# Five staging buffers for the first fifteen blocks of layer 1's weight sums, in a two-layer recurrent network

**Profiler page.** One profiled execution on the slowest core, in us unless ns is written; L12 is line 12 of the kernel. 1 busy time (PEld: TensorE's weight loads), 2 busy tenths in 40 slices (PEclk: granted clock), 3 DMA queues, 4 the chain that ended last, 5 costly groups with the idle time before them and its releaser, 6 DMA issues.

```text
span 1066.5 us, 11892 instructions; the slowest of 8 cores (1056.6 to 1066.5 us)
## 1 busy us (share of the span) xinstructions
PE 830.6 (78%) x3974; PEld 386.6 (36%) x3974; DVE 691.5 (65%) x1174; ACT 649.2 (61%) x829; POOL 95.0 (9%) x118
## 2 busy tenths in 40 slices
PE   2465669999688588768899999989999996467770
PEld 1432224443244233323354444435444442333220
DVE  5658669635565467776732589884238889539994
ACT  5778859756397475565477455457744455545651
POOL 0045200101100000100200001110000111000000
PEclk9999889999799899988999999999999999559785
DMA  8992189596766254776600044462003445202222
GB/s 256 343 339 87 60 247 324 165 303 224 204 218 210 94 143 98 150 122 122 109 20 1 1 30 44 48 64 54 1 1 19 43 59 60 30 1 12 28 21 20
DMA packets 31611, 116.61 MB, mean 109 GB/s; under 512 B 4352, under 2 KB 4608, under 8 KB 30272
## 3 DMA queue, kind: packets, MB, share of 16 engines
q1 hardware_dynamic: 21536, 88.58, 26.3%
q0 software_dynamic: 10016, 27.27, 20.2%
HBM read 98.01 MB, written 17.83 MB: 109 GB/s over the span
## 4 chain that ended last, share of the span: by engine, by line
PE 35%; issue 24%; ACT 15%; DVE 14%; DMA 8%; SPq 2%; POOL 1%; DVEq 0%; ACTq 0%; POOLq 0%
PE ps L362 15%; PE ps L398 12%; DMA stage<-l1p 4%; PE ps L460 3%; DMA stage<-w2p 3%; DMA w1f<-w1p 2%; ACT hq L896 2%; ACT stage L890 2%; ACT L917 2%; DVE l_c L675 1%; DVE l_c L710 1%; ACT absdump L825 1%; DVE l1q L640 1%; PE ps L372 1%; DVE l_ha L701 1%
## 5 line engine op out<-in xcount | busy, mean ns | idle before, releaser
L398 PE MATMUL ps<-xslot,l1q 128*128 128x512 bf16 x1024 | 252.2, 410 | 37.3 <-ACT l_gt L1024 18.6
L362 PE MATMUL ps<-xslot,w1q 128*128 128x512 bf16 x1024 | 244.8, 395 | 16.2 <-DVE w1q L635 8.4
L398 PEld LDWEIGHTS ps<-xslot,l1q 128*128 128x128 fp8e4 x1024 | 104.3, 104 | 180.3 <-issue 81.4
L372 PE MATMUL ps<-hq,w2q 128*128 128x512 bf16 x768 | 169.7, 379 | 0.0
L362 PEld LDWEIGHTS ps<-xslot,w1q 128*128 128x128 fp8e4 x1024 | 100.3, 101 | 138.3 <-issue 44.2
L896 ACT ACTIVATE hq<-ps,vp 128x512 bf16<-128x512 f32 x128 | 87.5, 693 | 75.8 <-PE ps L362 75.5
L372 PEld LDWEIGHTS ps<-hq,w2q 128*128 128x128 fp8e4 x768 | 75.2, 98 | 90.6
L1015 ACT ACTIVATE l_al<-l_al 128x512 f32<-128x512 f32 x32 | 20.2, 630 | 121.8 <-DVE l_al L682 121.8
L644 DVE TENSOR_REDUCE absc<-stage 128x1 f32<-128x1024 f32 x56 | 67.6, 1212 | 39.5 <-DMA stage<-l1p 29.3
L890 ACT ACTIVATE stage<-stage,scl 128x1024 int32<-128x1024 f32 x64 | 71.1, 1141 | 30.2 <-DMA stage<-w2p 17.7
L1058 POOL DMA_DIRECT2D outT<-l_c x32 | 28.2, 881 | 628.2 <-DVE l_c L714 628.2
(11 more groups left out here) (170 smaller groups left out, 1271.2 us busy)
## 6 DMA issues: line engine op xcount, KB each, us to landing
stage<-l1p SPq DMA_DIRECT2D x61, 512.0 KB, 5.0
stage<-w2p SPq DMA_DIRECT2D x58, 512.0 KB, 6.5
w1f<-w1p SPq DMA_DIRECT2D x8, 2048.0 KB, 40.0
outT<-l_c POOLq DMA_DIRECT2D x33, 256.0 KB, 6.8
xtile<-x SPq DMA_DIRECT2D x16, 512.0 KB, 14.4
xring<-xT POOLq DMA_DIRECT2D x27, 256.0 KB, 4.4
outT<-xring POOLq DMA_DIRECT2D x27, 256.0 KB, 6.1
xnspill<-xslot POOLq DMA_DIRECT2D x1, 1024.0 KB, 6.1
```

Of the source, the lines that this page charges most:

```text
L362: m = e.matmul(bank(b), w1q[p][:, c * 128:(c + 1) * 128], X[g][:, c, :], start=(c == 0), stop=(c == DC - 1))
L372: m = e.matmul(bank(b), w2q[j][:, c * 128:(c + 1) * 128], hq[j][:], start=(j == 0), stop=(j == J - 1))
L398: m = e.matmul(bank(w), l1q[4 * c + w][:, d * 128:(d + 1) * 128], src[:, d, :], start=(d == 0), stop=(d == DC - 1))
```

**Timings so far.**

- time, median of 3 runs: 1070.54 us (1065.59 to 1120.19)
- the profiled execution: its time, its span: 1068.05 us, 1066.5 us
- spans of the 8 cores: 1056.6 to 1066.5 us
- PE, DVE, ACT busy: 830.6, 691.5, 649.2 us (78%, 65%, 61%)
- DMA: 116.61 MB, mean 109 GB/s
- chain that ended last: PE 35%, issue 24%, ACT 15%, DVE 14%, DMA 8%
- sum of a block on VectorE (L644): 56 of 1212 ns, 39.5 us idle before them, 29.3 us of it ended by a load of `l1p`
- load of a block of `l1p`: 61 of 512 KB, 5.0 us from issue to landing (median)

**Task.**

```python
xn = layernorm(x)
s = attn0(xn)                                   # time shift, k, v, scan, output
g = silu(gelu(xn @ tern(W1).T + b1) @ tern(W2).T + b2)
x = x + s * g
xn = layernorm(x)
dt  = clip(softplus(bitlinear(xn, W_dt, b_dt)), 0.001, 1)   # 8-bit activations,
b_t, c_t = bitlinear(xn, W_x, b_x)                          # ternary weights,
s = linear_scan(dt, b_t) * tanh(c_t)                        # scale mean(abs(W))
g = silu(xn @ (tern(W_f) * scale).T)
x = x + s * g
```

**Patch.** Two staging buffers are added, in the two halves of the slot of the parked tile. The first fifteen of the 32 blocks go through five buffers (0, 1, 2, 8, 9) in turn, the others through three as before. A load into a new buffer waits, the first time, until the parked tile is in DRAM; and ScalarE writes into that slot only when the first fifteen sums have been made (which implies that the tile had been parked).

```diff
-        SOFF = (Y, Y + 4096, YT + 6 * 2048, XB, XB + 4096, YT, YT + 2 * 2048, YT + 4 * 2048)
-        stg = [at("stage%d" % k, SOFF[k], [128, 1024], F32) for k in range(8)]
+        SOFF = (Y, Y + 4096, YT + 6 * 2048, XB, XB + 4096, YT, YT + 2 * 2048, YT + 4 * 2048, XB + 3 * 8192, XB + 3 * 8192 + 4096)
+        stg = [at("stage%d" % k, SOFF[k], [128, 1024], F32) for k in range(10)]
...
-        s_S = [sem("stage_in%d" % k) for k in range(8)]
+        s_S = [sem("stage_in%d" % k) for k in range(10)]
...
-        KEEP = 6
+        KEEP, FIVE = 6, 15
...
         for i in range(32):
-            SLOT["a1", i] = i % 3
+            SLOT["a1", i] = (0, 1, 2, 8, 9)[i % 5] if i < FIVE else i % 3
...
                     elif k < 5:
                         e.wait_ge(s_f1, J)
+                    elif k < 8:
+                        e.wait_ge(s_stb, G)
                     else:
-                        e.wait_ge(s_stb, G)
+                        e.wait_ge(s_spill, 16)
...
                 if q and tt == 0 and g == 0:
-                    e.wait_ge(s_spill, 16)
+                    e.wait_ge(s_absd, n_abs(FIVE - 1, False))
+                    e.wait_ge(s_absa, n_abs(FIVE - 1, True))
```

**Forecast.** The landing of staged blocks was taken to pace the stage's start; a table load 7 to 8 us earlier, kept to the end, less about 1 us for new waits, gave 1063 us, 8 times in 10 between 1056 and 1069 us.

**Effect.** Change in run time: -0.71%.

| | before | after |
|---|---|---|
| time, median | 1069.69 us (5 runs) | 1060.57 us (5 runs, 1060.03 to 1061.56) |
| ratio of the runs | | 0.9929, 95% interval 0.9906 to 0.9952 |
| the profiled execution: its time, its span | 1068.05, 1066.5 us | 1061.56, 1059.9 us |

The change makes the kernel 0.7% faster, about 7.6 us. Medians here are over all executions; ratios and intervals leave out those in which the chip disturbed a core.

What follows compares the result with a forecast made beforehand.

Steps and rivals of the forecast that it cites:

- allowance for new waits: In the stage of layer 0's second feed-forward group: about 1 us taken off the gain for waits the change adds.
- the stall does not vanish: At the stage's start: the wait moves two blocks down the queue, to block 6 near 284.4 us, behind more finished work.
- the lead: ScalarE's table load for the inverse deviation comes near 289 us instead of 296.71, 7 to 8 us earlier, kept to the end.

**Why the prediction was right, and where its reason was off.**

**The size.** A gain of 7 to 8 us in the stage was forecast, cut to about 7 us by an allowance for new waits, which gave 1063 us from a median before of 1070.54 us; the measured time is 1060.57 us and the gain 7.6 us (0.9929 of the time before, 0.9906 to 0.9952). The main cause is that blocks 3 and 4 of layer 1's weights are loaded ahead, together with blocks 0 to 2. With that alone, and three buffers from block 5 on (blocks 5 to 7 still going out after the sums of blocks 0 to 2), the kernel took 0.9930 of the time before; with the five buffers but those two loads held back until VectorE's first and second sum, 0.9997.

**What bounded the stage.** The prediction said that the stage's start waits for the landing of a block, and neither for TensorE nor for the amount of loads. That held: before, VectorE waited 8.3 to 11.8 us for block 4 on the eight cores, TensorE stood idle behind it for 2.7 to 9.0 us, and with the change TensorE idles there on four cores not at all, on two up to 1.0 us and on two 3.0 us. On core 2 VectorE's wait read so (in brackets, the idle time before the sum and what ended it):

```profile
284.37 1.22 DVE L644 TENSOR_REDUCE absc<-stage 128x1 f32<-128x1024 f32 x1 [11.19 <-DMA stage<-l1p]
```

Why the loads went out so late is in the waits of the load queue of the kernel before, 249 to 290 us (who waited for whom: us in total, times, longest us):

```profile
SPq L286 <- DVE absc L644: 25.9, 5, 18.9
```

The loads into the three buffers went out from 250.0 us on, and with all three taken, from about 252 us, the queue stood 18.9 us until VectorE, still busy with the end of the group before, made the first sum. Two more buffers let two more loads pass in that time.

**Each landing serves a block further down.** The prediction took block 5 to land where block 3 had landed and block 6 where block 4 had, so that the stall moves two blocks down and stays, with the table load near 289 us set by block 6 and the work behind it. The first half held: with one block ahead instead of two the time was 0.9959 of that before, a gain of about 4.4 us, and the wait for block 4 fell to 4.2 to 7.6 us. On core 2 with the whole change the sums of blocks 5 and 6 began 10.9 and 14.6 us after the first sum, as those of blocks 3 and 4 had. The second half, that a load still sets the table load, held on five of the eight cores, and only on two of them was it block 6. On core 2 it happened almost to the letter, as its chain of waits with the change shows:

```profile
273.52 12.16 DMA stage<-l1p
285.70 1.22 DVE absc L646
286.92 0.61 DVE bst L720
287.53 0.61 DVE bst L721
```

Block 6's sum is the one at 285.70 us, and ScalarE's table load follows at 289.85 us. On core 4 it was block 6 as well, on cores 3, 5 and 7 block 5. But on cores 0, 1 and 6, with the slowest, core 0, among them, the step "the stall does not vanish" failed: no load is on the chain there (core 0 still waits 2.12 us for block 5, beside it), and TensorE's steps and ScalarE's sum of block 7 release the table load. That the size came out on these cores too is partly luck: 289 us is 19.3 us after core 2's first sum in the kernel before, and the steps that the prediction did not count end near there on cores 0 and 1 (18.9 us), though earlier on core 6 (15.94 us). With the loads of blocks 5 to 7 left out, the table load came another 2.2 us earlier (16.6 us after the first sum, median of the cores, beside 18.8 with the change and 25.8 before). So in the median about 2 us hang on loads still, and close under them lies a limit made of TensorE's and ScalarE's own steps, which the prediction had not worked out: 15.94 us where TensorE kept its full clock, and 18.88 us on a core where the clock was low in the first steps. By that run, more blocks ahead could hardly win more than these 2 us.

**What the prediction left out.** After its stall TensorE ran at half its clock for some 5 us. Busy time, granted clock and DMA share by stretch, first the kernel before on core 2:

```profile
281.00:287.20 6.20, 0.02 (x1) 0.05 (x2) 2.79 (x5) 1.90 (x4) 0.00 (x0) 0.60 0.69 221
287.20:292.30 5.10, 5.10 (x25) 2.86 (x26) 4.82 (x8) 0.65 (x1) 0.00 (x0) 0.50 0.75 213
```

(The columns are the stretch in us, its length, busy us of PE, PEld, DVE, ACT and POOL, then PEclk, DMA share and GB/s.) And the kernel after on core 0, where no such stall comes before:

```profile
281.90:290.00 8.10, 8.05 (x56) 4.32 (x55) 6.81 (x12) 3.64 (x6) 0.00 (x0) 1.00 0.95 343
```

A step in the stretch at 0.50, in the chain of the kernel before on core 2:

```profile
288.19 3.41 PE ps L362 x8
```

A granted clock of 0.50 is the lower of the two levels, 1.2 GHz, and 1.00 is 2.4 GHz. The eight matmuls of a step took 3.41 us there and 1.73 us at the full clock, so a part of the gain, about 1.7 us for each such step on the chain, is the clock that no longer falls, not the wait itself. No run here parts the two. The change does not keep the clock up everywhere: TensorE pauses 3.2 to 3.6 us for ScalarE's first results at the start of the group, before and after the change, and with the change the granted clock was 0.50 behind that pause on cores 0 (274.80 to 279.00 us) and 1, but 1.00 on core 6.

**New waits.** The 1 us set aside for them was not needed. On core 0, the slowest, ScalarE writes into the parked tile's slot with no idle time before it, and the sum it waits for had ended 5.6 us earlier.

**Kept to the end.** It was forecast that the lead stays, since the later chain repeats every 10.3 us through ScalarE and TensorE with no load in it. It does so after the change too, and in the medians of the cores 7.0 us at the table load are 7.3 us at the first ternary block and about 7.6 us in the time.

**What to carry to other kernels.**

When an engine waits for a load, look at what the load's own queue was waiting for before it: here it had stood idle for 18.9 us with all buffers taken, and two buffers more at that one place gave 0.9930 of the time before, as much as five buffers through block 14 gave (0.9929). Count the gain of a deeper prefetch block by block, and work out in advance what the other engines need for the same steps, because that limit takes over as soon as the load is out of the way. A stall of TensorE costs more than its own length if its clock falls behind it (here 3.41 us for a step in place of 1.73).

**What the runs showed that had not been expected.**

The same load of 512 KB lands in 3.5 us at the least and in 12.3 us at the most between 249 and 300 us of the kernel before, with a median of 5.2 us. The long ones (9.6 to 12.3 us, issued from 271.0 to 273.3 us) fall where the results and the next inputs of the group before (256 KB each) are moved too; the DMA engines were 0.87 busy from 271 to 285 us, at 219 GB/s. The Trainium skill, "DMA: Bandwidth & Descriptors", section "Anatomy of one DMA — SWDGE (gpsimd) path", gives 2.0 us and the bytes at 436 GB/s for a load that GpSimd issues; by an estimate from it 512 KB would take 3.2 us. The shortest landing here, issued by SyncE, is near it; the long ones are not. That the other transfers make them long fits the busy engines, but no run leaves those transfers out.

TensorE's clock did not fall alike after like pauses. In the kernel without the loads of blocks 5 to 7 TensorE idled 3.32 us on core 2 and 3.20 us on core 3 while ScalarE loaded its table for the first steps; then the same eight matmuls ran so on core 2:

```profile
267.52 3.57 PE L367 MATMUL ps<-xslot,w1q 128*128 128x512 bf16 x8 [3.32 <-ACT hq L901]
```

and so on core 3:

```profile
271.95 1.89 PE L367 MATMUL ps<-xslot,w1q 128*128 128x512 bf16 x8 [3.20 <-ACT hq L901]
```

The table load for the statistics came 18.88 us after the first sum on core 2 and 15.95 us on core 3, with no wait for a load on either: the difference of 2.9 us goes with the clock (granted 0.69 from 264.6 to 270 us on core 2, 1.00 from 269 to 274.4 us on core 3). The Trainium skill, "TensorE: Matmul & The Clock Gate", Part 1, says that "the default state is throttled, and activity releases the throttle"; core 2 agrees, and why core 3 kept its clock the runs don't show.
